# Second attention's inverse dealt anew, and norms that turn x whole or not at all

## The chip, the cores and the metric

One NeuronCore of a Trainium2 chip runs the whole program as one launch. The metric is device time in microseconds (us), the median of three runs. The core's engines run their own instruction streams and meet through semaphores: TensorE (PE, with weight loads shown as PEld), VectorE (DVE), ScalarE (ACT), GpSimd (POOL) and SyncE (SP), which issues most transfers.

## The reference

The input x has 4 batches of 256 tokens of 256 channels, 1024 tokens in all. Two decoder layers follow, six residual blocks:

```
x = x + attention0(ln(x))                    # 3 heads, softmax over queries
x = x + cross0(ln(x), ctx)                   # scores, a norm and a softmax over 256 columns
x = x + experts0(ln(x))                      # 16 experts, top 4, gated
x = x + attention1(ln(x))                    # 16 heads of width 16, delta rule:
#   A = I + beta * softmax(k k^T, strictly lower);  u = A^-1 v;  o = softmax(q k^T, causal) u Wo
x = x + cross1(ctx, ctx, masks, qc=ln(x))    # softmax(mask(q k^T * ln(x)))
x = x + experts1(ln(x))                      # 64 experts, top 8, bfloat16 products
```

## The kernel before

The stages run one after the other, each a block that all engines enter and leave together. x stays in SBUF as eight tiles of 128 tokens. The norms are called ln0 to ln5 in code.

**Norms** (`LayerNorm`, line 224). VectorE takes statistics of eight tiles (238), a reciprocal root by shifts and three rounds of three small operations (82 to 87), and normalises each tile (246). TensorE turns each tile by two transposes (264) into a ring of four PSUM banks. ScalarE copies the bank as the high half of x^T (271), VectorE subtracts it from the bank for the low half (253), and only this frees the bank. Products then take three passes over halves (93). ln2 and ln5 carry a router: products with split gate weights, collected by ScalarE (305) and turned back (298).

**First cross attention** (507). VectorE adds the halves again (584) for TensorE's first product (547).

**Between experts 0 and ln3.** SyncE reads x back in one transfer (830) and waits for it. Then POOL clears the semaphores (58), and ln3 starts. In ln3 POOL splits the projection weights: a copy (1203) and a subtract (1206).

**Second attention** (1098). SyncE spreads q and k over partitions by 18 transfers a batch (1128). The loop is written out in numbered steps, 16 a batch, each with scores of two heads (1469 to 1478), maxima (1664), exponentials (1621), transposes of e (1490) and ScalarE's copies (1641). Steps 0 to 7 of a batch are k k^T, 8 to 15 are q k^T. Tables deal the other work to steps counted from the batch's first, so that batch b's solve runs beside the scores of b+1 and b+2. A = I + L is inverted in diagonal blocks of 32: POOL copies the diagonals (1391), SyncE carries them through memory (`blocks_out`, `blocks_in`, 1420 and 1426), POOL scales the block (1400) and inverts both 16-wide halves (1366 to 1373), or VectorE does this for the last batch (`HALVES`). VectorE then makes the corner by parts W and Y (1708, 1709, table `REST`). SyncE writes the inverse (1444), sends out the next batch's blocks, waits for the write, reads the inverse back by four transfers (1452) and fetches the next blocks. `SOLVE` is eight rounds of TensorE and VectorE (1522 to 1548, 1733 to 1747). Then come `ATTEND` (1563), the weighing (1768), the projection (1582) and the addition to x (1773). ScalarE's copy for a batch from the third on waits until the solve of two batches before has used the buffer (1641).

**Second cross attention** (1801). In ln4 POOL clears the experts' table (1908) and adds the masks (1828). In the stage POOL fills the table by two selects (1915), splits the gate weights and casts four weights (1899). VectorE multiplies the scores with x (1856), adds the mask (1857), takes maxima (1859), and after the exponentials masks, sums and adds to x (1862 to 1865). **Experts 1** (1925) begins with POOL's cast of x to bfloat16 (1971) beside VectorE's choice of experts (622 to 641, 2050 to 2056).

## Time and profile before

| | |
|---|---|
| median of three runs | 1114.93 us (1112.77 to 1115.61) |
| profiled execution | 1115.71 us, its span 1113.9 us |
| TensorE, VectorE, ScalarE, POOL busy | 835.0, 675.4, 408.4, 361.9 us (75, 61, 37, 32% of the span) |
| ln3, ln4, second cross attention | from 480.79, 872.94, 890.77 us |
| loop of the second attention | 528 to 869.1 us |

In the profile's rows the first number is the start in us from the span's start, the second the length; then engine, source line, operation and operands. A bracket at the end tells how long the engine had been idle before it and what ended that.

### The profile page before, as it was taken

How to read it: one execution, taken by the hardware profiler on the slowest of the kernel's cores; microseconds unless marked ns; L12 is line 12 of the kernel's file. 1: busy time of each engine (PE TensorE's matmuls, PEld its weight loads, DVE VectorE, ACT ScalarE, POOL GpSimd, SP SyncE). 2: the span in 40 equal slices, each digit the busy share in tenths (PEclk: the TensorE clock that was granted, in tenths of full speed). 3: DMA queues.
4: the chain of work that ended last, by engine and by line, in shares of the span. 5: the costliest groups of instructions: out<-in, count | busy, mean ns of one | idle time of the engine just before them, and what ended most of it. 6: DMA issues, size and time to landing. Idle time of an engine off the chain costs nothing. (4 is left out here: it accounts for less than half of the span.)

```text
span 1113.9 us, 20437 instructions
## 1 busy us (share of the span) xinstructions
PE 835.0 (75%) x6974; PEld 576.3 (52%) x6987; DVE 675.4 (61%) x1641; ACT 408.4 (37%) x1150; POOL 361.9 (32%) x555
## 2 busy tenths in 40 slices
PE   8899513999999999627776595997647203899997
PEld 4799411666666666416554464765425202455554
DVE  3478697344454453065348474574746697788887
ACT  2433131333333333213787464564200111344543
POOL 0200101344544544234455441540000371244442
PEclk9999655999999999959898688587575656899999
DMA  4000261366456423226853354004020201144441
GB/s 143 6 1 1 79 215 51 90 160 182 109 139 146 102 44 50 44 63 86 161 87 54 70 78 77 3 2 77 3 39 3 104 0 57 49 126 127 125 125 52
DMA packets 99451, 87.06 MB, mean 78 GB/s; under 512 B 54150, under 2 KB 88070, under 8 KB 99110
## 3 DMA queue, kind: packets, MB, share of 16 engines
q1 hardware_dynamic: 90342, 73.22, 26.6%
q0 software_dynamic: 9024, 12.71, 6.5%
q8 instruction: 52, 0.85, 0.3%
q14 instruction: 33, 0.27, 0.1%
HBM read 61.85 MB, written 15.93 MB: 70 GB/s over the span
## 5 line engine op out<-in xcount | busy, mean ns | idle before, releaser
L899 PE MATMUL ps<-e_w,e_xgt 128*128 x376 | 158.7, 545 | 1.4 <-ACT e_xgt L950 1.4
L1621 ACT ACTIVATE a_e<-ps,a_nmax 128x128 f32<-128x128 f32 (+1 forms) x256 | 104.4, 422 | 97.1 <-DVE a_nmax L1664 97.0
L264 PE MATMUL ps<-ident,xn 128*128 128x128 f32 x96 | 22.0, 402 | 121.5 <-DVE xn L246 116.1
L1664 DVE TENSOR_REDUCE a_nmax<-ps 128x2 f32<-128x256 f32 (+1 forms) x128 | 65.3, 552 | 74.3 <-PE ps L1478 73.6
L848 POOL DMA_INDIRECT e_total<-e_y,e_ids x47 | 75.3, 1601 | 86.6 <-DMA e_total<-e_y,e_ids 49.6
L1899 POOL TENSOR_TENSOR e_wb<-e_staged,one 128x768 bf16<-128x768 f32 x48 | 72.1, 1504 | 88.7 <-PE ps L1992 88.7
L920 PE MATMUL ps<-e_w,e_ht 128*128 x376 | 89.5, 381 | 1.1 <-ACT e_ht L959 0.8
L840 POOL DMA_INDIRECT e_xg<-e_rows,e_ids x47 | 50.3, 1070 | 120.9 <-DVE e_ids L1056 114.1
L899 PEld LDWEIGHTS ps<-e_w,e_xgt 128*128 128x128 f32 x376 | 68.5, 192 | 40.8 <-issue 38.4
L1053 DVE COPY e_id_back<-ps 128x2 f32<-128x2 f32 x47 | 7.5, 159 | 134.8 <-PE ps L878 134.8
L1490 PE MATMUL ps<-ident,a_e 128*128 128x128 f32 x384 | 68.8, 328 | 25.1 <-ACT a_et L1641 24.0
L2038 ACT ACTIVATE e_sg<-ps 128x512 bf16<-128x512 f32 x96 | 57.3, 597 | 77.3 <-PE ps L2008 66.2
L264 PEld LDWEIGHTS ps<-ident,xn 128*128 128x128 f32 x96 | 17.0, 205 | 126.6 <-DVE xn L246 123.4
L1391 POOL COPY a_dg<-a_e 32x64 f32<-32x64 f32 x256 | 60.6, 263 | 63.2 <-ACT a_e L1621 47.3
L2064 DVE TENSOR_TENSOR e_sw<-ps,e_sg 128x512 f32<-128x512 f32 x96 | 66.2, 690 | 15.6 <-ACT e_sg L2038 12.1
L920 PEld LDWEIGHTS ps<-e_w,e_ht 128*128 128x128 f32 x376 | 67.8, 190 | 10.2 <-issue 2.9
L2070 DVE TENSOR_TENSOR e_h<-ps,e_sw 128x512 bf16<-128x512 f32 x96 | 66.3, 691 | 7.6
L1490 PEld LDWEIGHTS ps<-ident,a_e 128*128 128x128 f32 x384 | 52.0, 169 | 30.1 <-ACT a_e L1621 26.8
L1747 DVE COPY a_u<-ps 32x64 f32<-32x64 f32 (+1 forms) x160 | 33.1, 207 | 46.1 <-PE ps L1548 43.7
L1641 ACT ACTIVATE a_et<-ps 128x384 f32<-128x384 f32 x128 | 56.7, 508 | 10.1 <-PE ps L1528 6.4
L1992 PE MATMUL ps<-e_wb,e_h 128*128 128x256 bf16 x392 | 58.7, 273 | 1.1 <-DVE e_h L2070 1.1
L2016 PE MATMUL ps<-e_xb,e_wb 128*128 128x512 bf16 x192 | 57.4, 381 | 1.9 <-DVE e_sw L2064 1.9
(275 smaller groups left out, 1789.9 us busy)
## 6 DMA issues: line engine op xcount, KB each, us to landing
...
```

The costliest lines, as they stand in the source:

```text
L848: pool.indirect_dma_start(out=tables.total[:, :], out_offset=bass.IndirectOffsetOnAxis(ap=ids[:, b:b + 1], axis=0), in_=y[:, b % 2, :], in ...
L899: last = pe.matmul(k.ps[:, 2 * (b % 2) + m, 0:H0], xgt[:, b % 2, c, :], w[:, bass.ds(expert_of[b] % W0RING, 1), at:at + H0].rearrange("p a ...
L920: last = pe.matmul(k.ps[:, 4, 0:C], ht[:, b % 2, q, :], w[:, bass.ds(expert_of[b] % W0RING, 1), at:at + C].rearrange("p a n -> p (a n)"), ...
L1391: pool.tensor_copy(dg[rows, head % 4:head % 4 + 2, head // 4, t, :], e[rows, at % 2, :, col:col + BLOCK])\
L1490: last = pe.transpose(k.ps[:, 4 + i, g * P:(g + 1) * P], e[:, at % 2, i, g * P:(g + 1) * P], k.ident[:])
L1621: last = act.activation(e[:, at % 2, i, cols], bank[:, cols], ACT.Exp, bias=nmax[:, kind, head + i, t:t + 1], accum_out=den[:, kind, b % 2 ...
L1664: dve.tensor_reduce(nmax[:, kind, head:head + 2, t], pair[:, :, cols], AX.X, ALU.max, negate=True)\
L1899: pool.tensor_tensor(self.w[:, j, :], self.staged[:, j, :], self.k.one[:].broadcast_to([P, WCOLS]), ALU.mult)\
L1992: last = pe.matmul(k.ps[:, 4 + t // 2, (t % 2) * C:(t % 2 + 1) * C], h[hj][:, t * P:(t + 1) * P], w[:, j, 2 * C:3 * C], start=False, stop= ...
L2016: last = pe.matmul(ring(2), w[:, j, C + c * P:C + (c + 1) * P], xb[:, c, tok], start=c == 0, stop=c == KC - 1)
L2064: dve.tensor_tensor(sw[:, half, :], k.ps[:, (3 * n + 1) % 4, :], sg[:, half, :], ALU.mult)\
L2070: dve.tensor_tensor(h[j % 2][:, tok], k.ps[:, (3 * n + 2) % 4, :], sw[:, half, :], ALU.mult)\
```

## The change

ln1, ln2, ln4 and ln5 no longer split x^T. ln1, ln2 and ln5 copy it whole to one fp32 tile (`xt_whole`), whose ring of banks ScalarE's copy frees; ln4 doesn't turn x. The routers multiply by token tiles in fp32, straight into a PSUM bank. The first cross attention reads `xt_whole`. x comes back in four transfers on which ln3's statistics wait. In ln3 ScalarE makes the weights' high copy, and POOL's subtract waits for the normalised tiles.

In the second attention keys are spread ahead of queries, with semaphores of their own. POOL scales the diagonal halves, inverts, and only then scales the lower left quarter. The next batch's blocks go out after the reads of the inverse, not ahead of them. All tables are dealt anew, and the loop has 88 steps for 90.

In the second cross attention TensorE adds the masks in PSUM as products with the identity, VectorE reads them there, and ScalarE fills the experts' table after the exponentials. ScalarE also casts the first four weights and x, in ln5.

```diff
-                pe.wait_ge(low_out, i - 3)
+                pe.wait_ge(self.low_out if split else self.high_out, i - 3)
...
+        to = k.xt[0] if split else k.xt_whole
...
-            act.activation(k.xt[0][:, :, i * P:(i + 1) * P],
+            act.activation(to[:, :, i * P:(i + 1) * P],
...
-        k, gate_s = self.k, self.weights.gate_s
-        pe.wait_ge(self.weights.gate_split, 2)
-        for half in range(2):
-            pe.wait_ge(norm.low_out, TILES // 2 * (half + 1))
+        k, gate_w = self.k, self.weights.gate_w
+        pe.wait_ge(self.weights.gate_in, 16)
+        for t in range(TILES):
+            pe.wait_ge(norm.high_out, t + 1)
             for c in range(KC):
-                last = split_matmul(pe, k.ps[0:self.experts, 4 + half, :], [g[:, c, :] for g in gate_s],
-                                    [x[:, c, half * 512:(half + 1) * 512] for x in k.xt],
-                                    start=c == 0, stop=c == KC - 1)
-            last.then_inc(self.product, 1)
-        for t in range(TILES):
-            pe.wait_ge(self.out, t // 4 + 1)
-            last = pe.transpose(k.ps[:, 6, t * self.experts:(t + 1) * self.experts],
-                                self.logits_t[:, t * P:(t + 1) * P], k.ident[0:self.experts, 0:self.experts])
+                last = pe.matmul(k.ps[:, 6, t * self.experts:(t + 1) * self.experts],
+                                 k.xt_whole[:, c, t * P:(t + 1) * P], gate_w[:, c, :], start=c == 0, stop=c == KC - 1,
+                                 skip_group_check=True)
         last.then_inc(self.weights.routed, 1)
 
...
+    with nc.Block() as block:
+        @block.sync
+        def _(sp):
...
                     for c in range(KC):
 
-                        last = pe.matmul(k.ps[0:DC, b, 0:S], k.kv[:, b * TPB + c, :], p32[:, c, b * S:(b + 1) * S],
+                        last = pe.matmul(k.ps[0:DC, b, 0:S], k.kv[:, b * TPB + c, :], k.xt_whole[:, c, b * S:(b + 1) * S],
                                          start=c == 0, stop=c == KC - 1)
                     last.then_inc(mid_product, 1)
...
-                for b in range(B):
-                    tok = slice(b * S, (b + 1) * S)
-                    dve.tensor_tensor(p32[:, :, tok], k.xt[0][:, :, tok].bitcast(F32), k.xt[1][:, :, tok].bitcast(F32),
-                                      ALU.add).then_inc(whole, 1)
...
-                sp.dma_start(k.x[:], tables.total[0:TOKENS, :].rearrange("(t p) c -> p t c", p=P)).then_inc(x_back, 16)
-                sp.wait_ge(x_back, 16)
+                for b in range(B):
+                    sp.dma_start(k.x[:, TPB * b:TPB * (b + 1), :],
+                                 tables.total[S * b:S * (b + 1), :].rearrange("(t p) c -> p t c", p=P)).then_inc(k.x_back[b], 16)
...
-            for m in range(3):
+            for m in (LK, RK, LQ):
                 for a, part in enumerate((0, 1, 0) if m == RK else (0, 0, 1)):
...
-                        sp.dma_start(lt[b % 2][first:first + HD, m, :, :].bitcast(F32), rows).then_inc(slots_in[b % 2], 16)
+                        sp.dma_start(lt[b % 2][first:first + HD, m, :, :].bitcast(F32), rows)\
+                          .then_inc(queries_in[b % 2] if m == LQ else keys_in[b % 2], 16)
...
-            def prepare(pool):
+            def convert(act):
+                act.wait_ge(w_in, 16 * 7)
+                act.activation(w[0][:], w32[:], ACT.Copy).then_inc(w_split, 1)
...
-                pool.wait_ge(w_in, 16 * 7)
-                pool.tensor_tensor(w[0][:], w32[:], k.one[:].rearrange("p (a c) -> p a c", a=1)
-                                   .broadcast_to([P, KC, NW + VB]), ALU.mult).then_inc(w_split, 1)
                 pool.wait_ge(w_split, 1)
+                pool.wait_ge(norm.normed, TILES)
                 pool.tensor_tensor(w[1][:], w32[:], w[0][:].bitcast(F32), ALU.subtract).then_inc(w_split, 1)
 
-            layernorm(nc, k, "ln3", fetch, prepare)
+            layernorm(nc, k, "ln3", fetch, prepare, convert, arrivals=k.x_back)
...
-        HALVES = {13: range(0, 4), 14: range(4, 8), 15: range(8, 12), 16: range(12, 15)}
-        REST = {17: STEPS[0:1], 18: STEPS[1:2], 19: STEPS[2:3] + STEPS[4:5], 20: STEPS[3:4], 21: STEPS[5:6], 22: STEPS[6:7],
-                23: STEPS[7:8], 24: STEPS[8:9]}
-        SOLVE = {27 + s: s for s in range(BLOCKS1)}
-        INVERT_DEN, TURN_DEN, OUT_DEN, WEIGH_O, PROJECT, ADD = 35, 36, 37, 40, 41, 41
-        ATTEND = {35: range(0, 3), 36: range(3, 6), 37: range(6, 9), 38: range(9, 12), 39: range(12, 16)}
+        HALVES = {12: range(0, 4), 13: range(4, 8), 14: range(8, 12), 15: range(12, 15)}
+        REST = {17: STEPS[0:1], 18: STEPS[1:2] + STEPS[4:5], 19: STEPS[2:4], 20: STEPS[5:6], 21: STEPS[6:7], 22: STEPS[7:8],
+                23: STEPS[8:9]}
+        SOLVE = {26 + s: s for s in range(BLOCKS1)}
+        ATTEND = {34 + n: range(4 * n, 4 * n + 4) for n in range(4)}
+        INVERT_DEN, TURN_DEN, OUT_DEN, WEIGH_O, PROJECT, ADD = 34, 35, 36, 38, 39, 39
...
+                def scale_rest(b):
+                    pool.tensor_tensor(blk[:, HB:BLOCK, 0:HB], blk[:, HB:BLOCK, 0:HB],
+                                       s_of_block(b)[:, HB:BLOCK].rearrange("p (r o) -> p r o", o=1).broadcast_to([P, HB, HB]),
+                                       ALU.mult).then_inc(scaled, 1)
...
-                    pool.tensor_tensor(blk, blk, s_of_block(b).rearrange("p (r o) -> p r o", o=1).broadcast_to([P, BLOCK, BLOCK]),
-                                       ALU.mult).then_inc(scaled, 1)
+                    of_halves = s_of_block(b).rearrange("p (g r o) -> p g r o", g=2, o=1).broadcast_to([P, 2, HB, HB])
+                    pool.tensor_tensor(l_d[:, :, :, 0:HB], l_d[:, :, :, 0:HB], of_halves, ALU.mult).then_inc(halves_scaled, 1)
                     if b == B - 1:
+                        scale_rest(b)
                         continue
-                    pool.wait_ge(scaled, b + 1)
+                    pool.wait_ge(halves_scaled, b + 1)
...
                             last.then_inc(d_done, 1)
+                    scale_rest(b)
                     pool.wait_ge(d_done, b + 1)
+                    pool.wait_ge(scaled, b + 1)
...
-                    if b + 1 < B:
-                        blocks_out(b + 1)
                     sp.wait_ge(dy_out, 16 * (b + 1))
...
                     if b + 1 < B:
+                        blocks_out(b + 1)
                         blocks_in(b + 1)
...
                     if n == 0:
-                        pe.wait_ge(slots_in[b % 2], 16 * 18 * (b // 2 + 1))
+                        pe.wait_ge(keys_in[b % 2], 16 * 12 * (b // 2 + 1))
+                    if n == HN // 2:
+                        pe.wait_ge(queries_in[b % 2], 16 * 6 * (b // 2 + 1))
...
+                        if (kind, a) == ("W", 0):
+                            dve.wait_ge(scaled, b + 1)
+                            if b < B - 1:
+                                dve.wait_ge(d_done, b + 1)
...
-        def prepare(pool):
-            weights.clear_spread(pool)
-            pool.wait_ge(mask_cast, 2)
-            for b in range(B):
-                pool.tensor_tensor(masked[:, TPB * b:TPB * (b + 1), :], query_32[:],
-                                   key_32[:, b:b + 1, :].broadcast_to([P, TPB, S]), ALU.add).then_inc(mask_set, 1)
...
+            act.activation(identb[:], k.ident[:], ACT.Copy).then_inc(mask_cast, 1)
             act.wait_ge(mask_in, 32)
-            act.activation(query_32[:], query_mask[:], ACT.Copy).then_inc(mask_cast, 1)
-            act.activation(key_32[:], key_mask[:], ACT.Copy).then_inc(mask_cast, 1)
-
-        layernorm(nc, k, "ln4", fetch, prepare, convert)
+            act.activation(query_far[:], query_mask[:], ACT.Copy, scale=MASKED).then_inc(mask_cast, 1)
+            act.activation(key_far[:], key_mask[:], ACT.Copy, scale=MASKED).then_inc(mask_cast, 1)
+
+        layernorm(nc, k, "ln4", fetch, weights.prepare, convert, split=False, turned=False)
...
+            def _(pe):
+                pe.wait_ge(mask_cast, 3)
+                for b in range(B):
+                    for t in range(TPB * b, TPB * (b + 1)):
+                        pe.matmul(far(t), identb[:], query_far[:, t % TPB, :], start=True, stop=False, skip_group_check=True)
+                        last = pe.matmul(far(t), identb[:], key_far[:, b, :], start=False, stop=True, skip_group_check=True)
+                    last.then_inc(mask_set, 1)
...
                     act.activation(scores[:, t, :], scores[:, t, :], ACT.Exp, bias=nmax[:, t:t + 1]).then_inc(exped, 1)
+                weights.spread_out(act)
...
-                dve.wait_ge(mask_set, B)
                 for b in range(B):
                     tiles = slice(TPB * b, TPB * (b + 1))
                     link(dve.tensor_tensor(scores[:, tiles, :], scores[:, tiles, :], k.xn[:, tiles, :], ALU.mult))
-                    link(dve.scalar_tensor_tensor(out=scores[:, tiles, :], in0=masked[:, tiles, :], scalar=MASKED,
-                                                  in1=scores[:, tiles, :], op0=ALU.mult, op1=ALU.add))
+                    dve.wait_ge(mask_set, b + 1)
+                    link(dve.tensor_tensor(scores[:, tiles, :], scores[:, tiles, :],
+                                           k.ps[:, b, :].rearrange("p (t s) -> p t s", t=TPB), ALU.add))
                     dve.tensor_reduce(nmax[:, tiles], scores[:, tiles, :], AX.X, ALU.max, negate=True).then_inc(ready, 1)
...
-                    link(dve.scalar_tensor_tensor(out=scores[:, t, :], in0=masked[:, t, :], scalar=0.5, in1=scores[:, t, :],
-                                                  op0=ALU.is_lt, op1=ALU.mult, accum_out=den[:, t:t + 1]))
+                    link(dve.scalar_tensor_tensor(out=scores[:, t, :], in0=far(t), scalar=-0.5, in1=scores[:, t, :],
+                                                  op0=ALU.is_gt, op1=ALU.mult, accum_out=den[:, t:t + 1]))
...
-    def clear_spread(self, pool):
-        pool.memset(self.spread[:], 0.0).then_inc(self.spread_set, 1)
-
-    def prepare(self, pool):
-        pool.wait_ge(self.spread_set, 1)
-        for half in range(2):
-            part = self.spread[half * E1:(half + 1) * E1, :].rearrange("p (e r) -> p e r", e=E1)
-
-            pool.affine_select(out=part, in_=part, compare_op=ALU.not_equal, fill=1.0, base=0,
-                               pattern=[[-1, E1], [0, H1]], channel_multiplier=1).then_inc(self.spread_set, 1)
-        pool.wait_ge(self.spread_set, 3)
-        split_gate(pool, self, E1)
-        pool.sem_inc(self.cast_done, RING)
+    def prepare(self, pool, norm):
+        pool.tensor_tensor(self.pattern[:], self.k.ident[:, 0:E1], self.k.ident[:, E1:P], ALU.add).then_inc(self.pattern_set, 1)
+        pool.memset(self.h[1][:], 0.0).then_inc(self.zeroed, 1)
+
+    def spread_out(self, act):
+        act.wait_ge(self.pattern_set, 1)
+        act.activation(self.spread[:].rearrange("p (e r) -> p e r", e=E1),
+                       self.pattern[:].rearrange("p (e o) -> p e o", o=1).broadcast_to([P, E1, H1]), ACT.Copy)\
+           .then_inc(self.spread_set, 1)
+
+    def convert(self, act):
+        act.sem_inc(self.cast_done, RING)
         for j in range(RING):
-            pool.wait_ge(self.weights_in[j], 16)
-            self.cast(pool, j)
+            act.wait_ge(self.weights_in[j], 16)
+            act.activation(self.w[:, j, :], self.staged[:, j, :], ACT.Copy).then_inc(self.cast_done, 1)
+
+    def finish(self, act, norm):
+        act.wait_ge(norm.high_out, TILES)
+        act.activation(self.xb[:], self.x_whole[:], ACT.Copy).then_inc(self.x_cast, 1)
...
-                pool.memset(h[1][:], 0.0).then_inc(zeroed, 1)
-                pool.tensor_tensor(xb[:], k.xt[0][:].bitcast(F32), k.xt[1][:].bitcast(F32), ALU.add).then_inc(x_cast, 1)
...
                 pe.wait_ge(x_cast, 1)
```

## Rows read from the trace of the kernel before

**Rows 1.** The windows of four stretches; columns: from:to, length, busy of each engine, clock.

```profile
528.00:869.10 341.10, 246.12 (x3792) 175.66 (x3792) 192.99 (x499) 161.46 (x645) 104.43 (x348) 0.75 0.32 54
...
630.50:640.45 9.95, 8.90 (x248) 6.80 (x252) 7.14 (x25) 7.18 (x30) 8.08 (x22) 0.92 0.11 29
...
701.27:710.26 8.99, 8.99 (x168) 6.67 (x172) 4.61 (x16) 4.96 (x20) 7.50 (x20) 0.50 0.02 5
...
872.90:890.70 17.80, 3.91 (x16) 3.06 (x16) 16.71 (x44) 4.65 (x10) 10.16 (x5) 0.50 0.46 162
```

**Rows 2.** The timeline of VectorE, then of TensorE, ln1 to cross attention: start, length, instruction.

```profile
126.38 1.70 DVE L253 TENSOR_TENSOR xt<-ps,xt 128x256 fp32r<-128x256 f32 x4 [0.27 <-ACT xt L271]
...
128.40 1.90 DVE L584 TENSOR_TENSOR x_p<-xt 128x512 f32<-128x512 f32 x3 [0.32 <-PEq L315]
...
129.15 5.97 PE L547 MATMUL ps<-x_p,kv 128*64 128x256 f32 x16 [1.95 <-DVE x_p L584]
```

**Rows 3.** The timeline of TensorE, the router of ln2.

```profile
168.29 4.44 PE L93 MATMUL ps<-xt,e_gate_s 128*16 128x512 f32 x12
...
173.40 0.41 PE L298 MATMUL ps<-ident,ln_logits_t 16*128 16x16 f32 x4 [0.33 <-ACT ln_logits_t L305]
```

**Rows 4.** The source line 264, its weight loads: min, median, max ns, first and last start.

```profile
L264 PEld LDWEIGHTS ps<-ident,xn x96: 138/230/231, 34.2 to 932.7; 128*128 128x128 f32 x96
```

**Rows 5.** SyncE's waits at the end of experts 0, and VectorE's next start.

```profile
SPq L809 <- DMA x<-e_total: 4.9, 1, 4.9
...
480.79 2.71 DVE L238 BATCH_NORM_STATS2 ln_stats<-x 128x6 f32<-128x256 f32 x8 [20.04 <-PEq L58]
```

**Rows 6.** The timeline of VectorE in ln3.

```profile
487.11 2.80 DVE L87 SCALAR_TENSOR_TENSOR ln_rstd<-ln_t,ln_rstd 128x8 f32<-128x8 f32 x1
...
489.94 5.91 DVE L246 TENSOR_SCALAR xn<-x,ln_mv,ln_rstd 128x256 f32<-128x256 f32 x8
```

**Rows 7.** The timeline of TensorE, first scores of the second attention.

```profile
530.88 0.48 PE L1469 MATMUL ps<-a_lt 48*128 48x128 f32 x2 [4.72 <-DMA a_lt<-a_et]
```

**Rows 8.** SyncE and TensorE from write to solve, first batch, then the last.

```profile
605.23 0.62 SPq L1444 DMA_DIRECT2D a_dy<-a_inv  x1
...
605.90 10.43 SPq L1420 DMA_DIRECT2D a_de<-a_dg  x4
...
623.16 0.62 PE L1548 MATMUL ps<-a_vq,a_xtri 32*32 32x16 f32 x32 [9.94 <-issue]
...
818.71 0.52 SPq L1444 DMA_DIRECT2D a_dy<-a_inv  x1
...
834.19 0.62 PE L1548 MATMUL ps<-a_vq,a_xtri 32*32 32x16 f32 x32 [11.37 <-DMA a_xtri<-a_dy]
```

**Rows 9.** VectorE, TensorE and ScalarE around the projection and the copies of the loop.

```profile
675.16 0.95 DVE L1709 TENSOR_REDUCE a_inv<-a_prod 128x48 f32<-128x768 f32 x1
...
676.77 3.56 PE L1582 MATMUL ps<-a_wo,a_ot 128*128 128x256 f32 x8 [3.48 <-DVE a_ot L1768]
...
681.45 1.02 DVE L1664 TENSOR_REDUCE a_nmax<-ps 128x2 f32<-128x256 f32 x2 [4.74 <-PE ps L1478]
...
649.41 0.87 ACT L1641 ACTIVATE a_et<-ps 128x384 f32<-128x384 f32 x2 [3.09 <-PE ps L1528]
```

**Rows 10.** POOL and VectorE from the second cross attention into ln5.

```profile
890.75 11.96 POOL L1915 TENSOR_SCALAR_AFFINE_SELECT e_spread<-e_spread 64x6144 f16<-64x6144 f16 x2 [6.61 <-PEq L1838]
...
890.77 6.30 DVE L1856 TENSOR_TENSOR x_scores<-x_scores,xn 128x512 f32<-128x512 f32 x1 [0.40 <-PEq L315]
...
912.12 0.69 DVE L1857 SCALAR_TENSOR_TENSOR x_scores<-x_masked,x_scores 128x512 f32<-128x512 f32 x1
...
922.55 2.71 DVE L238 BATCH_NORM_STATS2 ln_stats<-x 128x6 f32<-128x256 f32 x8 [0.53 <-PEq L1838]
...
928.26 2.68 DVE L246 TENSOR_SCALAR xn<-x,ln_mv,ln_rstd 128x256 f32<-128x256 f32 x8
```

**Rows 11.** The timeline of VectorE, start of experts 1.

```profile
940.90 3.86 DVE L624 TENSOR_TENSOR e_e<-e_logits,e_top 128x512 f32<-128x512 f32 x1
```

140 lines of the change are left out of this document (64 added, 76 removed).

## The prediction

> **What bounds the kernel now.** I read the table of engines first, then the stretches of time, then in each stretch which wait ends last. TensorE is busy for 75% of the span, but that share is a mean over unlike stages. The windows show it [rows 1]: in the fifth norm, ln4, VectorE is busy for 16.71 of 17.80 us and TensorE for 3.91, while in the second attention's loop (341.10 us) no engine fills the time and the chain passes between all of them. The two expert loops are TensorE's own, and the change leaves their bodies alone. So I price three kinds of place: stretches that VectorE sets, the starts and ends of stages, and the chain of the second attention.
>
> **The change part by part.** All sums stand against the profiled execution, 1115.71 us (span 1113.9 and 1.8 around it); the median of the runs shown, 1114.93, is 0.8 lower, and I take that off at the end. Norms are numbered as in the code, ln0 to ln5.
>
> *ln1 and first cross attention.* The four adds at line 584 go; TensorE waits for the first of them, from 128.40 to 129.15, 0.75 [rows 2]. In ln1 the subtracts (four in 1.70, with a wait of 0.27 for the copies between) go, and TensorE's turning of the later tiles no longer waits for them: the last subtract and two such waits, 1.0, with bounds 0.4 and 1.7. Together -1.7.
>
> *Routers of ln2 and ln5.* Out go twelve wide products, two copies and eight small transposes, in ln2 from 168.29 to 173.81 [rows 3]. In come 16 fp32 products, which are two entries each, as line 547's 8 products are 16 entries [rows 2]. Each of the 32 entries loads a 128x128 f32 block; such loads take 138 ns at the full clock and 230 at the half clock [rows 4], so 4.4 to 7.4 us in all. They can start about 0.5 earlier, at 167.8, since the transposes ahead of them have no VectorE to wait for. With half of them at either clock that is 5.9 and the end at 173.7: no gain, bounds -1.5 and +1.4, and the same for ln5. The split of the gate weights on POOL was hidden.
>
> One rule speaks against this. The Trainium skill, "TensorE: Matmul & The Clock Gate", section "Weight-path perf modes", says that the fast weight load is on only where the weights aren't FP32. By it each new product would pay a full load however narrow it is, and with all at the slow row the sum is +1.4 twice in place of nothing. I keep the mean of the two rows, because loads of this very shape appear at both.
>
> *Read-back of x.* SyncE issues the transfer and waits 4.9 for its landing; only then are the semaphores released, and ln3 starts at 480.79 [rows 5]. Now the flight lies beside the release, and three more issues (at most 0.62 each, as the write's [rows 8]; 1.4 in all) come ahead of it: 4.9 less 1.4, -3.5. If the last quarter lands late, its statistics wait: bound -2.
>
> *ln3.* POOL's copy of the weights holds a 128x8 VectorE operation for 2.80, of which some 0.2 is its own, and POOL's subtract behind it stretches the eight normalising operations to 5.91 [rows 6], against 2.68 in ln5 [rows 10]. The copy goes to ScalarE and the subtract waits for the last normalise: -2.6 and -3.2, so -5.8. The subtract then lies beside the transposes and copies; uncovered it costs at most 1.
>
> *Second attention, start.* First scores wait 4.72 for spread transfers [rows 7]. With the keys first, 12 of 18 are waited for; I take -2.6, between 0 and -4.7, as ScalarE loads its table at that time. Half of it, 1.3, reaches the first solve, since SyncE's queue of v transfers comes ahead of the first blocks.
>
> *Second attention, order and deal.* The inverse's write is issued at 605.23; the blocks' four transfers behind it take 10.43 to issue, and the first solve comes 17.93 after the write. In the last batch nothing stands between, and it is 818.71 to 834.19, 15.48 [rows 8]. So -2.4. One step less before the write saves its maxima (1.02 [rows 9]) and a gap: -1.3. The first solve comes 5.0 earlier. Then the later batches lose. Batch 1's write came at 676.11, ahead of the projection (676.77 to 680.33), which lay inside the flight; the next maxima follow at 681.45 [rows 9]. Now the inverse's last part comes in the step after the projection: maxima 1.0 and 2.4 of its own behind 681.1, so 684.5, less one whole step (3.5), 681.0. That is 4.9 later, less 2.4 of flight: +2.5. Batch 2 likewise: +2.5. Batch 3 has no flight to win, and one solve step (3.4) more lies ahead of its inverse: +3.4. Two inverse parts in one step cost 0.6 each in batches 1 and 2. ScalarE's wait for the previous batch's last solve (3.09 idle, of which 0.8 delays others [rows 9]) goes twice: -1.6. Loop: -5.0 + 2.5 + 2.5 + 3.4 + 1.2 - 1.6 = +3.0. The bounds lie far apart, since a solve step costs 3.3 at full clock (three in 9.95) and 4.5 at half (two in 8.99) [rows 1], and the pauses move: -11 to +15.
>
> *ln4 and second cross attention.* POOL's memset, mask sums, selects and casts leave, and ln4 has no transposes or subtracts. It ends after 5.7 and 2.7 (statistics with root, and normalise, as in ln5 [rows 10]) and 0.5 for the barrier: 8.9 instead of 17.8 [rows 1], -8.9. In cross attention the multiply takes 6.30, held by the selects (11.96), and the masked add behind it waits on as long; clean it is 0.69 [rows 10]. Now: four times three such operations, 8.3; the eight tiles as before, from 913.45 (two operations after 912.12) to 922.0, 8.5; 0.5 for TensorE's first masks and 0.5 for the barrier: 17.8 instead of 31.8. -14.0, together -22.9. Three covers: ScalarE fills the expert table in one operation of 6144, at most 7.0 by the copies of 384 (0.435 each [rows 9]), behind exponentials that end 7.5 before VectorE does; what is over delays the experts. The scores' transfer, issued in ln4's first microsecond, must land within those 8.9; what it lacks is paid in full. ScalarE's four casts in ln5 (3.5 by the same rate) lie beside 5.7 of statistics.
>
> *Start of experts 1.* POOL's cast of x stretches one VectorE operation to 3.86 [rows 11], 0.69 by its size; the cast is now ScalarE's inside ln5. -3.2.
>
> Sum: -1.7 + 0 - 3.5 - 5.8 + 3.0 - 22.9 - 3.2 = -34.1, hence 1081.6, and against the median 1080.8: I forecast 1081.
>
> **Rivals.**
> *A: the loop gains.* If the denser deal keeps TensorE's clock up in batch 1's and 2's solve steps (eight and three, 1.2 each), the loop stands at 3 - 13 = -10: 1068. For it: the first batch's steps do run at full clock [rows 1]. Against: half clock came in both later batches, and their long waits stay.
>
> *B: the blocks come late.* The blocks' transfers now stand behind the reads of the inverse. If they take 10.43 to issue there too [rows 8], the blocks land some 7 later; slack is about 3 for batches 1 and 2 and under 1 for batch 3, so the stalls are 4 + 4 + 6, +14: 1095. Against: those 10.43 came behind the write, and without them the whole way from write to solve is still 15.48, so it was the write's flight that held them. The Trainium skill, "DMA: Bandwidth & Descriptors", section "Two DMAs through the same engine are not ordered", says that descriptors within one queue start in order, by which the blocks would wait for the reads; the 10.43 behind the write is a row of that kind.
>
> *C: not what it says.* VectorE stays held, now by ScalarE's operations and the later subtract, so that ln3 gains nothing and cross attention 8 less: +14, 1095. Against: ln5's 2.68 ran with ScalarE copying beside it [rows 10].
>
> *D: slower.* TensorE stays at half clock for the whole loop of the second attention. With a mean of 0.75 about 170 of its 341 us ran at full, and steps of 3.3 become 4.5: +60 on top of +3.0 there, against -37 elsewhere: 1141. It decides from +34, when over 55% of the full-clock time is lost. Against: the new deal has no longer pause than the old.
>
> **How the numbers follow.** Forecast 0.58, A 0.14, B 0.17, C 0.08, D 0.03. The forecast's own range is 1074 to 1090; with the near halves of A and of B and C it is 1067 to 1097. Runs of this kernel agree within about 0.3% (3.3 us), which I take as the least change that can be told. Faster 0.96 (all cases but D, less a sliver), within the bound 0.01, slower 0.03.
>
> **What would show it.** Right: ln4 under 10 us and second cross attention under 19; no VectorE operation over 1 us in the latter; the first solve 15 to 16 us after the write in every batch; the loop at 341 to 348 us. Wrong: a DMA wait ahead of the first multiply in cross attention, a wait of VectorE for blocks in the inverse, routers that end over 6 us after the last transpose, or another mean clock in the loop than 0.75.

## The result and the profile after

The kernel after takes 1073.58 us (median of four, 1065.50 to 1079.91), the kernel before beside it 1113.85 (1108.34 to 1115.61): a ratio of 0.965, 95% interval 0.961 to 0.969. The forecast was 1081 with a range of 1067 to 1097, so time and range hold; the median lies just under the forecast's own range, 1074 to 1090, and by medians the gain is 40.3 us, more than the 34.1 of the sum. The execution that was profiled is the slowest of the four, 1079.91 (span 1078.2); by the prediction's own comparison, profiled against profiled, the sum was -34.1 and the measured difference is -35.8. It is smaller than that of the medians mostly because this execution is the slowest of its four. Term by term it agrees less well:

| stretch, before to after (us) | before | after | measured | predicted |
|---|---|---|---|---|
| ln1 and first cross attention | 41.43 | 38.79 | -2.6 | -1.7 |
| ln2 with its router | 16.45 | 13.85 | -2.6 | 0 |
| experts 0 | 296.22 | 297.56 | +1.3 | 0 |
| issue of the read-back to ln3's first statistics | 10.29 | 8.32 | -2.0 | -3.5 |
| ln3's first statistics to the first scores | 50.08 | 42.40 | -7.7 | -5.8 - 2.6 |
| first scores to the last addition | 338.22 | 342.26 | +4.0 | +3.0 + 2.6 |
| ln4 | 17.83 | 8.69 | -9.1 | -8.9 |
| second cross attention | 31.77 | 17.66 | -14.1 | -14.0 |
| ln5 with its router | 16.48 | 17.08 | +0.6 | 0 |
| start of experts 1 | 15.70 | 12.51 | -3.2 | -3.2 |

What lies outside these stretches adds -0.4 together. (The prediction counts the loop from the old time of the first scores, so the 2.6 of an earlier start stands in both rows, with opposite signs.)

The page of the kernel after: busy time and share of each engine, and the clock that TensorE was granted in 40 slices of the span.

```profile
PE 830.4 (77%) x6998; PEld 578.8 (54%) x7011; DVE 630.4 (58%) x1605; ACT 414.8 (38%) x1146; POOL 319.2 (30%) x543
...
PEclk9999765899999999968898698598565655999999
```

Before, TensorE was busy for 835.0 us and VectorE for 675.4; now they are at 830.4 and 630.4. The 45 us that are gone are VectorE's: subtracts, additions, and operations that POOL had stretched. The run of sixes, eights and fives in the clock is still the second attention.

The timeline of VectorE in ln4 and the second cross attention, and of ScalarE (start, length, instruction, idle before it and what ended that); it answers [rows 10] and the last of [rows 1].

```profile
863.96 2.71 DVE L241 BATCH_NORM_STATS2 ln_stats<-x 128x6 f32<-128x256 f32 x8 [4.04 <-PEq L58]
...
872.65 0.69 DVE L1847 TENSOR_TENSOR x_scores<-x_scores,xn 128x512 f32<-128x512 f32 x1 [0.32 <-PEq L303]
...
873.78 0.69 DVE L1849 TENSOR_TENSOR x_scores<-x_scores,ps 128x512 f32<-128x512 f32 x1 [0.43 <-PE ps L1831]
...
890.32 2.06 DVE L241 BATCH_NORM_STATS2 ln_stats<-x 128x6 f32<-128x256 f32 x6 [0.54 <-PEq L1824]
...
882.16 5.30 ACT L1909 ACTIVATE e_spread<-e_pattern 128x6144 f16<-128x6144 f32 x1
```

The multiply is 0.69 where it was 6.30, the masked add 0.69, no operation of the stage is over 1 us, and ScalarE's filling of the experts' table (5.30) ends at 887.46, ahead of ln5's first statistics at 890.32. The first multiply waits 0.32 for the barrier and for no transfer. These two stages give 23.2 of the 35.8.

The same view of ScalarE, VectorE, POOL and TensorE in ln3 and at the first scores; it answers [rows 6] and [rows 7].

```profile
481.57 1.51 ACT L1158 ACTIVATE a_w<-a_w 128x1568 fp32r<-128x1568 f32 x1 [19.94 <-DMA a_wo<-in_a_wo]
...
481.78 2.67 DVE L249 TENSOR_SCALAR xn<-x,ln_mv,ln_rstd 128x256 f32<-128x256 f32 x8
...
484.61 3.51 POOL L1183 TENSOR_TENSOR a_w<-a_w 128x1568 fp32r<-128x1568 f32 x1 [4.90 <-DVE xn L249]
...
517.67 0.48 PE L1455 MATMUL ps<-a_lt 48*128 48x128 f32 x2 [2.01 <-PEq L1187]
```

Normalising takes 2.67 (5.91 before); POOL's subtract now starts as it ends. The first scores wait 2.01 for the barrier at the end of ln3's block (PEq L1187) and no longer 4.72 for a transfer. With the split's 5.8 taken from the 7.7, 1.9 is left for the keys ahead of the queries, where 2.6 was forecast.

Then the queue of SyncE and TensorE from write to solve of the first batch, the first solve of the second batch and its projection; it answers [rows 8] and [rows 9].

```profile
592.96 0.62 SPq L1429 DMA_DIRECT2D a_dy<-a_inv  x1
...
603.09 2.23 SPq L1435 DMA_DIRECT2D a_xtri<-a_dy  x4
...
605.36 3.46 SPq L1405 DMA_DIRECT2D a_de<-a_dg  x4
...
608.61 0.63 PE L1534 MATMUL ps<-a_vq,a_xtri 32*32 32x16 f32 x32 [9.25 <-issue]
...
682.84 0.57 PE L1534 MATMUL ps<-a_vq,a_xtri 32*32 32x16 f32 x28 [8.63 <-DMA a_xtri<-a_dy]
...
658.12 3.78 PE L1568 MATMUL ps<-a_wo,a_ot 128*128 128x256 f32 x8 [3.21 <-DVE a_ot L1759]
```

A flight is the way of a transfer from its issue to its landing. The write goes out at 592.96, the reads at 603.09, and only behind them the blocks, which take 3.46 to issue (10.43 behind the write before). The first solve comes 15.65 after its write; the four batches show 15.65, 15.62, 16.50 and 15.69, where before it was 17.93, 17.82, 17.54 and 15.48. The row at 682.84 is the new weak place: TensorE stands still for 8.63, waiting for the inverse, and the projection that used to lie inside this flight (658.12) is long over.

### The profile page after: what moved, and what is told of

Read it like the earlier page. It is cut to its first block and busy times, and to the rows that moved or that the text cites. A ratio compares the mean times of both kernels' runs of the same rounds, so it can differ in the third digit from the quotient of the medians.

```text
span 1078.2 us, 20436 instructions
## 1 busy us (share of the span) xinstructions
PE 830.4 (77%) x6998; PEld 578.8 (54%) x7011; DVE 630.4 (58%) x1605; ACT 414.8 (38%) x1146; POOL 319.2 (30%) x543
## 5 line engine op out<-in xcount | busy, mean ns | idle before, releaser
L1895 POOL TENSOR_TENSOR e_wb<-e_staged,one 128x768 bf16<-128x768 f32 x44 | 64.6, 1467 | 132.4 <-PE ps L1987 132.4
L1476 PE MATMUL ps<-ident,a_e 128*128 128x128 f32 x384 | 65.7, 317 | 31.1 <-ACT a_et L1630 30.1
L1368 POOL COPY a_dg<-a_e 32x64 f32<-32x64 f32 x256 | 57.3, 249 | 65.3 <-ACT a_e L1607 59.2
L267 PE MATMUL ps<-ident,xn 128*128 128x128 f32 x80 | 17.4, 394 | 75.2 <-DVE xn L249 72.6
L1476 PEld LDWEIGHTS ps<-ident,a_e 128*128 128x128 f32 x384 | 49.3, 162 | 36.7 <-ACT a_e L1607 34.7
L1019 DVE SCALAR_TENSOR_TENSOR e_hits<-e_lanes,e_place 128x1024 f16<-128x1024 f32 x47 | 57.2, 1216 | 0.2
```

What stands on the lines that cost most here:

```text
L1476: last = pe.transpose(k.ps[:, 4 + i, g * P:(g + 1) * P], e[:, at % 2, i, g * P:(g + 1) * P], k.ident[:])
L1895: pool.tensor_tensor(self.w[:, j, :], self.staged[:, j, :], self.k.one[:].broadcast_to([P, WCOLS]), ALU.mult)\
```

## The experiments

"The run again" is the kernel after, run once more: the comparisons below are with it where nothing else is said. It shares its chip with the three experiments that follow it. The others ran on two other chips, where the kernel before took 1111.49 and 1112.21 (1112.56 beside the run again).

**The kernel after, again.** No edit; it tells how far two executions of one kernel lie apart.

> The changed kernel once more, on the same chip as the three that follow, and a second trace of it. Theory: its runs differ by 14 us (1065.5 to 1079.9) because the granted clock of TensorE falls at other places; then all stages that VectorE sets (ln4 8.7, second cross attention 17.7 us) repeat within 0.2, and whatever differs lies in the second attention's solve steps (3.1 or 4.5 each), in the router of ln5 (3.7 or 6.9) and in the expert loops. Rival: the transfers differ; then the way from the inverse's write to the first solve (15.6, 15.6, 16.5, 15.7) moves by over 1.

1078.76 (1076.17 to 1083.77; ratio 0.970, 0.963 to 0.977). Its profiled execution (1083.77) has every stage from ln1 on within 0.6 us of the first one's, but for experts 1 (0.9) and the loop, at 346.96 where the first had 342.26. From write to solve it takes 15.52, 15.63, 16.31 and 15.52, within 0.2 of the first, so the transfers are not what differs. So of what follows, a difference under some 5 us in the loop is not told apart by one profile, and the two medians of this one kernel lie 5.2 apart.

**The old tables in the new kernel.** Everything else of the change stays, SyncE's order included.

```diff
-        HALVES = {12: range(0, 4), 13: range(4, 8), 14: range(8, 12), 15: range(12, 15)}
+        HALVES = {13: range(0, 4), 14: range(4, 8), 15: range(8, 12), 16: range(12, 15)}
...
-        SOLVE = {26 + s: s for s in range(BLOCKS1)}
-        ATTEND = {34 + n: range(4 * n, 4 * n + 4) for n in range(4)}
-        INVERT_DEN, TURN_DEN, OUT_DEN, WEIGH_O, PROJECT, ADD = 34, 35, 36, 38, 39, 39
+        SOLVE = {27 + s: s for s in range(BLOCKS1)}
+        ATTEND = {35: range(0, 3), 36: range(3, 6), 37: range(6, 9), 38: range(9, 12), 39: range(12, 16)}
+        INVERT_DEN, TURN_DEN, OUT_DEN, WEIGH_O, PROJECT, ADD = 35, 36, 37, 40, 41, 41
```

> Only the tables of steps of the kernel before, all else as changed. Theory of the prediction (the new deal costs: the write comes behind the projection's stall): the loop, 342.3 us from first scores to last addition in the changed kernel, becomes some 6 to 7 shorter, 336, and the time falls by as much. Rival (the deal gains by two steps fewer and by the removed wait of ScalarE's copies): the loop is 4 to 8 longer, 347 to 350.

1065.94 (1059.40 to 1066.81; ratio 0.960, 0.953 to 0.966): the new tables cost 12.8 us by the medians (7.6 against the kernel after's first median). The way is the one that was expected, the size about twice the 6 to 7. Of the prediction's terms these belong to the tables: 4.9 and 4.9 for the later inverse of batches 1 and 2 (the 2.4 taken off there belongs to SyncE's order, which this kernel keeps), 3.4, 1.2, -1.6 and -1.3, together 11.5; with the flights still taken off it is 6.7. What it is made of is seen in what ended TensorE's idle time before the solve's products. First the kernel after, then the one with the old tables; the columns are what ended the idle time, us and times. The pauses stand twice, for the products and for their weight loads.

```profile
  DMA a_xtri<-a_dy: 66.4, 6
```

```profile
  DMA a_xtri<-a_dy: 31.4, 6
```

Halved for that, the difference is 17.5 us of waiting for the inverse's way through memory; the loops are 342.26 and 326.39 long, 15.9 apart. From a batch's first solve to the next batch's write it is 53.0, 55.0 and 48.7 with the old tables and 58.6, 59.4 and 50.9 with the new (64.5, 61.1 and 51.0 in the run again). The clock differs too. The windows of the run again, then of the old tables, over the first solve steps of batch 0, the rest of them, and the first of batch 1 (from:to, length, busy of TensorE, its loads, VectorE, ScalarE, POOL, then the granted clock, DMA share, GB/s):

```profile
604.00:620.00 16.00, 14.82 (x276) 11.05 (x276) 8.41 (x27) 7.09 (x30) 7.38 (x16) 0.50 0.28 58
...
620.00:640.00 20.00, 20.00 (x427) 15.25 (x426) 11.26 (x35) 10.25 (x41) 8.76 (x30) 0.53 0.69 98
...
684.00:700.00 16.00, 15.36 (x280) 11.45 (x281) 7.79 (x28) 7.43 (x30) 7.00 (x15) 0.50 0.34 62
```

```profile
604.00:620.00 16.00, 14.55 (x320) 10.79 (x320) 9.82 (x32) 7.86 (x33) 7.74 (x17) 0.70 0.27 57
...
620.00:640.00 20.00, 17.53 (x412) 13.04 (x412) 15.33 (x43) 11.96 (x49) 13.08 (x47) 0.83 0.71 121
...
673.00:689.00 16.00, 14.81 (x354) 11.16 (x354) 9.45 (x32) 8.52 (x37) 7.20 (x15) 0.72 0.26 54
```

It is 0.50, 0.53, 0.50 against 0.70, 0.83, 0.72. From one solve step of batch 0 to the next it is 4.5 to 5.2 seven times in the run again; with the old tables it is 4.5 and 4.8, and then 3.1 to 3.2 four times. In the first profile of the kernel after only the first three take 4.5, so this part is not in every execution; the waits are.

**SyncE's old order in the new kernel.** The next batch's blocks go out ahead of the reads again, the tables stay new.

```diff
+                    if b + 1 < B:
+                        blocks_out(b + 1)
                     sp.wait_ge(dy_out, 16 * (b + 1))
...
                     if b + 1 < B:
-                        blocks_out(b + 1)
                         blocks_in(b + 1)
```

> Only SyncE's order of before (next batch's blocks out ahead of the wait for the write), all else as changed. Theory (the blocks delay what comes behind the write): from write to first solve 17.5 to 18 instead of 15.6 in batches 0 to 2, 15.6 in batch 3; time +6 to +7. Rival (the blocks' later landing in the changed kernel costs what the order gains): the way is longer, but the first inverse parts come earlier, and the time is within 2 of the changed kernel's.

1079.71 (1077.90 to 1084.47; ratio 0.971, 0.964 to 0.977), 1.0 over the run again, which the intervals don't part. The way from write to solve is back at 17.66, 17.34 and 17.81 in the three batches that have blocks behind them, 2.1, 1.7 and 1.5 over the run again, and 15.44 in the last. So the mechanism is as forecast, at 1.5 to 2.1 in place of 2.4. The time is within 2 of the kernel after's, which is the expectation's rival and not its +6 to +7. From a first solve to the next write it is 0.7, 3.0 and 0.5 shorter than in the run again, as the rival says; but a difference of the clock would do the same, and the loop (349.87 against 346.96) moved by less than two executions of one kernel do. What the order is worth in time is therefore not shown.

**POOL's memset and selects again.** The experts' table is cleared in ln4 and filled by two selects of POOL in the cross attention, as before; the masks stay in PSUM.

```diff
+            @block.gpsimd
+            def _(pool):
+                weights.select(pool)
...
-                weights.spread_out(act)
...
-        pool.tensor_tensor(self.pattern[:], self.k.ident[:, 0:E1], self.k.ident[:, E1:P], ALU.add).then_inc(self.pattern_set, 1)
+        pool.memset(self.spread[:], 0.0).then_inc(self.spread_set, 1)
```

> POOL fills the experts' table again (memset in ln4, two selects in the second cross attention) instead of ScalarE; masks stay in PSUM. Theory (POOL's operations hold those of VectorE that read two operands in SBUF, while one that reads PSUM goes on): the first multiply is held about 6 us and the second until the selects end at 12, the masked add runs at its 0.69 between; second cross attention 26 to 27 instead of 17.7, ln4 2 to 3 longer, time +10 to +13. Rival (it was the masks' sums and casts that held VectorE, or the stage waits for something else): under +3.

1087.95 (1084.12 to 1090.76; ratio 0.978, 0.971 to 0.985), +9.2; ln4 is 11.16 (8.70 in the run again) and the cross attention 25.56 (17.67), +10.4 by the stages (expected: 26 to 27 for the cross attention, +10 to +13 in time). The timeline of POOL, then of VectorE:

```profile
873.94 12.46 POOL L1914 TENSOR_SCALAR_AFFINE_SELECT e_spread<-e_spread 64x6144 f16<-64x6144 f16 x2 [5.12 <-SPq L1824]
...
873.88 0.69 DVE L1850 TENSOR_TENSOR x_scores<-x_scores,xn 128x512 f32<-128x512 f32 x1 [0.32 <-PEq L303]
...
876.34 4.42 DVE L1850 TENSOR_TENSOR x_scores<-x_scores,xn 128x512 f32<-128x512 f32 x1
...
880.79 0.69 DVE L1852 TENSOR_TENSOR x_scores<-x_scores,ps 128x512 f32<-128x512 f32 x1
...
882.12 4.82 DVE L1850 TENSOR_TENSOR x_scores<-x_scores,xn 128x512 f32<-128x512 f32 x1
```

The two selects run back to back, 6.27 and 6.12 us, and cover the stretch. The first multiply (0.69) starts just before them. The next two take 4.42 and 4.82, and each ends some 0.55 after a select does (at 880.21 and 886.40). The add that stands between them, reading one operand from PSUM, is 0.69 under the second select. So the prediction's reading of [rows 10] holds, and the masks' move into PSUM has a second use: the add isn't held by the selects. The Trainium skill, "SBUF — State Buffer", section "Who interferes with whom", says that a VectorE instruction with two SBUF inputs contends with a GpSimd instruction that reads SBUF and one with at most one SBUF input, outside the two-port modes, does not; these rows, 4.42 and 4.82 against 0.69, agree.

**ln3's split on POOL again.** POOL copies and subtracts the weights as before, without the wait for the normalised tiles.

```diff
-            def convert(act):
-                act.wait_ge(w_in, 16 * 7)
-                act.activation(w[0][:], w32[:], ACT.Copy).then_inc(w_split, 1)
...
+                pool.wait_ge(w_in, 16 * 7)
+                pool.tensor_tensor(w[0][:], w32[:], k.one[:].rearrange("p (a c) -> p a c", a=1)
+                                   .broadcast_to([P, KC, NW + VB]), ALU.mult).then_inc(w_split, 1)
...
-                pool.wait_ge(norm.normed, TILES)
```

> All as in the changed kernel, but ln3's weights are split on POOL again, copy and subtract, without the wait for the normalised tiles. Theory (POOL's copy and subtract hold VectorE's small operation and stretch its normalising ones): from ln3's start to the first scores 48 instead of 42.4, the normalising operations 5.9 for 2.67, time +5 to +6. Rival (the gain of this stretch came from the keys spread first, and the subtract now ends the stage anyway): under +1.5.

ln3's start to the first scores takes 48.21 where it takes 42.4 with ScalarE's copy: +5.8, the term of the prediction to the tenth. The time, 1081.47 (1076.36 to 1089.91; ratio 0.974, 0.967 to 0.981), lies 2.7 over the run again, on another chip and inside both spreads, where +5 to +6 was expected: the stage shows the term and the median doesn't. Timeline of POOL, then of VectorE:

```profile
478.82 2.80 POOL L1178 TENSOR_TENSOR a_w<-a_w,one 128x1568 fp32r<-128x1568 f32 x1 [1.80 <-DMA a_wo<-in_a_wo]
...
481.70 3.48 POOL L1181 TENSOR_TENSOR a_w<-a_w 128x1568 fp32r<-128x1568 f32 x1
...
478.89 2.75 DVE L87 SCALAR_TENSOR_TENSOR ln_rstd<-ln_t,ln_rstd 128x8 f32<-128x8 f32 x1
...
481.68 5.91 DVE L249 TENSOR_SCALAR xn<-x,ln_mv,ln_rstd 128x256 f32<-128x256 f32 x8
```

2.75 and 5.91 are the two lengths of [rows 6], beside the same two operations of POOL.

**The inverse's write as four transfers, with the old tables.** If the flight is what costs, it must be looked at by itself. The old tables come back as above, and VectorE and POOL too count the write's landing to 64.

```diff
-                    sp.dma_start(dy[b].rearrange("g i t q c r -> q (g i t) (c r)"),
-                                 inv.rearrange("p c r -> p (c r)")).then_inc(dy_out, 16)
-                    sp.wait_ge(dy_out, 16 * (b + 1))
+                    for q in range(P // BLOCK):
+                        sp.dma_start(dy[b][:, :, :, q, :, :].rearrange("g i t c r -> (g i t) (c r)"),
+                                     inv[BLOCK * q:BLOCK * (q + 1), :, :].rearrange("p c r -> p (c r)")).then_inc(dy_out, 16)
+                    sp.wait_ge(dy_out, 64 * (b + 1))
```

> The changed kernel with the tables of steps of before, and the write of the inverse as four transfers of 32 partitions for one of 128. Theory (during the one write the transfer engines are busy for 17% of the time, so it is its shape that takes 10 us): from write to first solve 10 to 12 instead of 15.5 in batches 0 and 3, little in batch 1, where TensorE waits only 1.9; time 1054 to 1060 against 1066 with the tables alone. Rival (the time is the transfer's way and four issues add to it): 15 to 17, time the same or +2.

1046.02 (1042.81 to 1050.99; ratio 0.942, 0.937 to 0.947), 20 us under the old tables alone (1054 to 1060 was expected). The queue of SyncE and the first solve, to be held against the fence of the kernel after above:

```profile
589.28 1.71 SPq L1430 DMA_DIRECT2D a_dy<-a_inv  x4
...
593.49 2.29 SPq L1436 DMA_DIRECT2D a_xtri<-a_dy  x4
...
599.09 0.62 PE L1535 MATMUL ps<-a_vq,a_xtri 32*32 32x16 f32 x32 [0.45 <-issue]
```

From the write's first issue to the first read's it is 4.21 where it was 10.13, and the solve follows at 9.82 where it was 15.65. In batch 3 it follows at 9.15; in batches 1 and 2 at 14.87 and 13.70, but there TensorE works until then and waits for nothing. The packets over the write's flight, and the queue's row (packets, MB, share of the 16 engines' time), first of the kernel after (593 to 603), then of this one (589.28 to 593.49):

```profile
DMA packets 133, 0.54 MB, mean 54 GB/s; under 512 B 4, under 2 KB 4, under 8 KB 132
...
q1 hardware_dynamic: 132, 0.52, 18.3%
```

```profile
DMA packets 193, 0.54 MB, mean 128 GB/s; under 512 B 64, under 2 KB 64, under 8 KB 192
...
q1 hardware_dynamic: 192, 0.52, 49.0%
```

One transfer of 512 KB keeps the 16 engines busy for 18.3% of the time, less than the quarter that four engines have; four of 128 KB keep them busy for 49.0%, which four engines could not. Beside the 128 packets of 4 KB the one write has 4 small ones, the four writes have 64, 16 each. The Trainium skill, "DMA: Bandwidth & Descriptors", section "Why a DMA increments its semaphore by 16 and not by 1", says that a transfer uses as many of the 16 engines as the largest number up to 16 that divides the outermost dimension on both sides. The write's outermost dimension in memory is 4, that of each quarter 32, and the shares and the small packets agree with 4 engines and 16; that each small packet stands for one engine is argued from their number.

**The weighing ahead of the inverse's last part, with the old tables.** VectorE weighs the attention's output before it takes up the inverse, so that the projection can start sooner.

```diff
+                    if due(step, WEIGH_O) >= 0:
+                        weigh_o(due(step, WEIGH_O))
                     for b, steps in events(step, REST):
                         invert(b, steps)
                     if due(step, INVERT_DEN) >= 0:
                         invert_den(due(step, INVERT_DEN))
-                    if due(step, WEIGH_O) >= 0:
-                        weigh_o(due(step, WEIGH_O))
```

> The changed kernel with the tables of before, and VectorE weighs a batch's output ahead of the inverse's last part in the same step, for after it. Theory (the projection waits for this weighing, 2.4 us of inverse ahead of it): the long step of each batch (8.8) becomes 6.4, or less where TensorE's clock then stays up; time -4 to -8 against the tables alone (1066). Rival (the write comes 0.7 later and is waited for, so that what the projection gains the first solve waits): within 2.

1066.95 (1065.49 to 1070.73; ratio 0.960, 0.956 to 0.965): no change from the old tables' 1065.94, so the rival held. TensorE's rows say where the gain went:

```profile
657.03 1.99 PE L1568 MATMUL ps<-a_wo,a_ot 128*128 128x256 f32 x8 [1.12 <-DVE a_ot L1759]
...
675.61 0.63 PE L1534 MATMUL ps<-a_vq,a_xtri 32*32 32x16 f32 x32 [6.04 <-DMA a_xtri<-a_dy]
```

The projection is 1.99 (3.62 with the old tables alone) and its step 4.86 (8.85), from its scores to the next step's; but the solve behind it now stands for 6.04 where it stood for 1.93: 4.0 gained in the step and 4.1 given back at the next wait, which is again the inverse's flight.

**Products that nobody reads, with the old tables.** TensorE gets 90 of them ahead of the first solve in batch 0 and 130 in batch 3, behind the wait for everything but the inverse, and 26 and 22 idle transposes at the starts of ln3 and ln5, to see whether the clock can be kept up across the pauses.

```diff
+        for n in range(warm):
+            pe.transpose(k.ps[:, 7, 0:P], k.ident[:], k.ident[:])
...
-                        pe.wait_ge(xt_in[b % 2], 16 * 4 * (b // 2 + 1))
...
+                        for n in range({0: 90, 3: 130}.get(b, 0)):
+                            pe.matmul(k.ps[:, 6, 3 * P:4 * P], identb[:], mask[KK][:], start=True, stop=True,
+                                      skip_group_check=True)
+                        pe.wait_ge(xt_in[b % 2], 16 * 4 * (b // 2 + 1))
```

> The changed kernel with the tables of before; TensorE computes 90 and 130 products that nobody reads while it waits for the inverse in batches 0 and 3, and 26 and 22 idle transposes at the start of ln3 and ln5. Theory (the clock falls while TensorE waits, and the solve's first steps, 4.5 each, and ln5's router, 6.9, pay for it): first solve steps of batch 0 at 3.1 to 3.4, solve of batch 3 to the last addition 30 to 32 instead of 34, ln5's router under 5; time -4 to -10 against the tables alone. Rival (the clock falls all the same and the added products run at half and end late): the way from write to first solve over 17, time +2 to +8.

1065.64 (1060.77 to 1069.57; ratio 0.958, 0.953 to 0.964): no change, where -4 to -10 was expected. TensorE's timeline, windows with the clock as their third column from the end, and ln5's router:

```profile
598.82 5.19 PE L1532 MATMUL ps<-a_mask,a_identb 128*128 128x128 bf16 x90
...
606.32 0.36 PE L1539 MATMUL ps<-a_vq,a_xtri 32*32 32x16 f32 x21 [2.31 <-DMA a_xtri<-a_dy]
...
598.82:606.32 7.50, 5.19 (x92) 5.01 (x90) 0.00 (x0) 2.28 (x10) 0.00 (x0) 1.00 0.87 114
...
606.32:612.00 5.68, 5.68 (x118) 4.20 (x119) 3.13 (x12) 2.48 (x10) 0.00 (x0) 0.57 0.70 142
...
612.00:618.00 6.00, 6.00 (x119) 4.44 (x118) 2.87 (x10) 2.48 (x10) 4.28 (x8) 0.50 0.02 8
...
887.15 3.68 PE L294 MATMUL ps<-e_gate_w,xt_whole 128*128 128x64 f32 x32
```

The 90 products filled 5.19 us, then the engine stood for 2.31. Over both the clock was 1.00, but over the first 5.7 us of the solve it was 0.57 and behind that 0.50. With the old tables alone it is 0.50 from 604.5 to 612 and 0.86 from 612 to 618, so the products moved the fall to a later place, out of the pause and into the solve. Batch 0 takes 57.5 from its first solve to the next write where the old tables alone take 53.0, the loop 332.52 in place of 326.39, and batch 3, with its 130 products, 34.5 from solve to last addition in place of 34.0. ln3 is as before (42.38 to the first scores). In ln5 the router's 32 entries take 3.68 in place of 6.92 and the stage 12.90 in place of 17.08, though the old tables without any transposes had 14.71. So, by these two profiles, the same time holds a gain of 1.8 in ln5 and a loss of 6.1 in the loop. Here a filler that ended 2.31 before the end of the wait it was to cover didn't keep the clock for the solve; whether a longer one would is not shown.

**The write as four transfers, with the new tables.** The same edit as above in the kernel after: if the tables' cost is the exposed flight it must go, if it is the denser steps it must stay.

> The changed kernel, its own tables, with the write of the inverse as four transfers of 32 partitions. Theory (the new tables cost 13 us because the write comes behind the projection, so that TensorE has nothing to do in its flight and its clock falls): a flight of 9.5 instead of 15.6 is saved whole in all four batches, so the loop is 20 to 26 shorter than the changed kernel's 342 to 347, the time 1050 to 1058, and the gap to the same with the old tables (1046) shrinks from 13 to 4 to 10. Rival (the tables cost by the denser steps, not by the flight): the gap stays at 12 or more, 1059 and above.

1043.43 (1042.11 to 1054.20; ratio 0.941, 0.936 to 0.946) against 1046.02 with the old tables, on another chip: the gap of 12.8 is gone, where 4 to 10 was expected to be left. The idle time ahead of the solve's products, to be held against the two rows above:

```profile
  DMA a_xtri<-a_dy: 26.5, 6
```

From 66.4 to 26.5, and the loop from 342.26 to 309.65, 3.5 over the 306.13 of the old tables with the same write, which one profile doesn't tell apart; write to solve is 9.71, 9.25, 10.21 and 9.12. So what the new tables cost is the flight that they no longer cover, with whatever clock goes with it, and not the work that they pack into one step.

**What the runs point to.** Four transfers, the weighing first and 22 idle transposes in ln5, once with the old tables, once with the new:

> The changed kernel with the tables of before, the write as four transfers, the weighing ahead of the inverse's last part, and 22 idle transposes at the start of ln5. Theory (the weighing gained nothing while the write's flight set the first solve; with the flight short the projection does): the long step 6.4 or less instead of 8.8 in two or three batches, each passed on to the end, and ln5 13 instead of 17: 1034 to 1041. Rival (the first solve still waits for the write, now 0.7 later): only ln5's 4, so 1042 to 1046.

> The same with the changed kernel's own tables. Theory (there the weighing is ahead of the write itself, so all that the projection gains, 2 us and its slower clock, the write gains): 6 to 12 below the changed tables with the four transfers alone, 1040 to 1048, still above the old tables. Rival (with a short flight two steps fewer decide): below the old tables with the same edits.

1043.33 (1036.30 to 1045.83; ratio 0.936, 0.932 to 0.940) and 1039.15 (1033.27 to 1045.92; ratio 0.936, 0.932 to 0.941). Both beat the kernel after, and they aren't told apart from each other, nor from the four transfers alone (1046.02 and 1043.43). The first is where its rival put it, with a loop of 309.51 against 306.13 without the weighing: the weighing gained nothing there. The second has a loop of 302.39 against 309.65; that it would stay above the old tables isn't borne out. With the transposes ln5 is 12.90 in the second and 16.56 in the first, so they are no certain gain.

## Why the prediction was right, and where it was wrong

**Right, with the size.** ln4, the second cross attention, ln3's split and the start of experts 1 are the four terms whose price was read from the same operations elsewhere in the trace, unheld: -31.9 predicted, and -9.1, -14.1, -5.8 (by the run that undid it) and -3.2 measured, -32.2. The covers named for them held: ScalarE's fill ended 2.86 ahead of ln5, the scores' transfer was waited for by nobody, and POOL's subtract cost some 0.4 of the 1 allowed (TensorE stands for 1.59 behind ln3's transposes, and for 1.20 where the split is all POOL's).

**Routers, 0 each: wrong both ways.** The term took the mean of the loads at the two clocks. TensorE in ln2, then in ln5:

```profile
165.18 3.74 PE L292 MATMUL ps<-e_gate_w,xt_whole 128*128 128x16 f32 x32
...
899.96 6.92 PE L292 MATMUL ps<-e_gate_w,xt_whole 128*128 128x64 f32 x32
```

The 32 entries are 3.74 in ln2, 117 ns each, and 6.92 in ln5, 216 each, where the sum had 5.9 for both and bounds of 4.4 and 7.4. The granted clock over these two stretches is 0.96 and 0.50: one level in each and not a mixture, so the mean of [rows 4] describes neither, and the stages gave -2.6, outside the bound of -1.5, and +0.6. ln5's router ended 6.72 after the last transpose, which the prediction had named as a sign of being wrong. Which level would come could not be read from the old products either: before, the clock over ln2's router was 0.72 and over ln5's (933.00 to 939.03) 0.75. Nor is it settled by the kernel: ln5 took 14.71 with the old tables, where nothing in ln5 differs. The step that failed is to carry a mean into a term with two levels; both ends should have gone into the range of each. The rule of the Trainium skill, "TensorE: Matmul & The Clock Gate", section "Weight-path perf modes", that FP32 weights get no fast load, agrees with the entries here: 117 ns with 16 columns and 115 with 64 (3.68 for 32, in the run with unread products), so the load sets them and not the width. But by it the sum was +1.4 twice, and in ln2 the narrow fp32 products still win, because twelve wide ones and their way back are gone.

**Read-back, -3.5: too much by 1.5.** SyncE's queue, its wait at the end of the block, POOL's drain there (an instruction of POOL's own queue; ns, then its start), and VectorE's first statistics; then the drain before:

```profile
466.95 1.92 SPq L804 DMA_DIRECT2D x<-e_total  x4
...
SPq L782 <- PEq L782: 2.0, 1, 2.0
...
L782 POOLq DRAIN  x1: 7932/7932/7932, 462.9 to 462.9; - x1
...
475.27 2.77 DVE L241 BATCH_NORM_STATS2 ln_stats<-x 128x6 f32<-128x256 f32 x8 [17.84 <-PEq L58]
```

```profile
L809 POOLq DRAIN  x1: 7696/7696/7696, 466.7 to 466.7; - x1
```

The four issues end at 468.87, and the flight is beside the release as foretold (no statistics wait for x). But the block's end is reached 2.0 later, and POOL is what comes last there: its drain runs from 462.9 to 470.8. Before, it ran from 466.7 to 474.4 and was over before x had landed, at 475.8. POOL issued its last scatter at 463.12, inside the drain; that the drain is as long as it is because of this scatter wasn't tried. The step that failed is that the sum took SyncE's wait as the last one without asking which engine would be the last when it was gone.

**ln1 and first cross attention, -1.7.** -2.6 (-2.15 in the run again). TensorE's first product after the wait, which was 1.95 idle in [rows 2]:

```profile
127.33 5.47 PE L536 MATMUL ps<-xt_whole,kv 128*64 128x256 f32 x16 [0.73 <-PEq L303]
```

0.73 idle and 5.47 of products, against 1.95 and 5.97: the products themselves ran half a microsecond shorter, at a clock of 0.66 over them where it was 0.61, and that wasn't in the sum.

**The loop, +5.6 from the first scores: right as a sum, wrong in its terms.** Measured +4.0, and +8.7 in the run again. With the old tables the same new kernel has 326.39, -11.8, where the prediction's remaining terms (three flights of 2.4, less 1.3 of the early start that is lost on the way) make -5.9. And the tables then cost 15.9 and 20.6 in the two profiles, 12.8 in the medians, where its terms make 11.5. So the gains of the other edits were taken too small and the price of the tables too small as well, and the two misses cancel. That the total was met is luck to this extent. What the second lacked is the longer stand of TensorE in the flight and, in the run again, the clock: rival A's mechanism with the opposite sign, 4.5 and more for 3.1 in up to seven steps of a batch. That the longer pause is what lowers this clock is argued: with four transfers and the old tables the first solve of batch 0 waited for only 0.45, and its first two steps still took 4.5 and 5.4. The sign named for the flight held in three batches of four: the third took 16.50, not 15 to 16. Which of the other edits gave the 5.9 that weren't foretold is open; the order alone is 5.3 by the way from write to solve and 1 by the median.

**The rivals.** A (1068, the denser deal keeps the clock up) fell as to its cause: the clock over the loop is 0.80 with the old deal, 0.76 and 0.71 with the new. The median of the kernel after, 1073.58, lies between A's 1068 and the forecast, and the run again's 1078.76 beside the forecast, so the time alone would not have told them apart. B (blocks late) fell: the blocks take 3.46 to issue behind the reads, and no wait of VectorE for them stands ahead of an inverse. There is one such wait for POOL in the loop of the first profile, 4.29 in batch 0, whose blocks the new order doesn't move, and the run again doesn't have it. With the old tables and the same order VectorE does wait for POOL's blocks, 0.53, 1.42 and 1.91 in batches 1 to 3, which is B's mechanism in small. C fell with normalising at 2.67 and multiplies at 0.69. D fell: the clock over the loop is 0.76 and 0.71 in the two profiles, 0.75 before.
